# Counting degrees in a graph kernel: signs on ScalarE and one product of differences instead of one-hots on VectorE

## What was changed

`low_hot` (1 where the low bits equal the column, made by VectorE in bf16) becomes `low_sign`: ScalarE's Sign of column - low + 0.5, which is +1 from the edge's own column on and -1 ahead of it. The product accumulated in `psD` then holds sums of signs, each column's being that of its neighbour below plus twice the count of the edges that belong to it. After the attention VectorE copies the sums to SBUF, one fp32 product with a constant matrix `step_w` (half the difference of neighbours, with a wrap for column 0) turns them to counts, and `deg` is made from that. `step_w` is made at the start by five linked VectorE operations. ScalarE makes the four signs of a group ahead of its wait for the group's scores, once the previous group's degree products are done. The signal of the degree operands is split in two, one from each engine. `stage` is also cut to the part in use.

```diff
@@ -144,7 +144,7 @@
         src_i = sb("src_i", [P, NCOL], I32)
         dst_i = sb("dst_i", [P, NCOL], I32)
         bkt_b = sb("bkt_b", [P, NT], BF16)
-        low_b = sb("low_b", [P, NT], BF16)
+        low_c = sb("low_c", [P, NT])
         pair1 = sb("pair1", [P, NCOL, 2], I32)
 
 
@@ -213,10 +213,12 @@
         root = sb("root", [P, NS])
         dinv = sb("dinv", [P, NS])
 
-        stage = sb("stage", [P, 2, UNIT, D])
+        stage = sb("stage", [P, D])
         centre = sb("centre", [P, NS])
         hT = sb("hT", [D, 2, P])
-        low_hot = sb("low_hot", [P, GRP, P], BF16)
+        low_sign = sb("low_sign", [P, GRP, P], BF16)
+        step_w = sb("step_w", [P, P])
+        signs_n = sb("signs_n", [P, NS])
         bkt_hot = sb("bkt_hot", [P, GRP, NS], BF16)
 
         turned = [gotf[:, n * LANE:(n + 1) * LANE].rearrange("p (h c) -> p h c", h=2) for n in range(2)]
@@ -320,7 +322,10 @@
         s_shT = sem("skip_turned_kept")
         s_smm = sem("skip_product")
         s_tab = [[sem("table0_a"), sem("table0_b")], [sem("table1_a"), sem("table1_b")]]
-        s_hots = sem("degree_hots")
+        s_lows = sem("degree_signs")
+        s_bkts = sem("degree_buckets")
+        s_degs = sem("degree_signs_summed")
+        s_degc = sem("degree_counts")
         s_degmm = sem("degree_products")
         s_rows = sem("rows_loaded")
         s_rowf = sem("rows_float")
@@ -663,6 +668,12 @@
                     p = g % 2
                     G0 = i * GPI + g
 
+                    if not (first and g == 0):
+                        act.wait_ge(s_degmm, G0)
+                    for j in range(GRP):
+                        ins = nc.scalar.activation(low_sign[:, j, :], iota_b[:], ACT.Sign,
+                                                   bias=low_c[:, bass.ds(i * TPI + (g * GRP + j), 1)])
+                    ins.then_inc(s_lows, 1)
                     act.wait_ge(s_score, G0 + 1)
                     if not (first and g < 2):
 
@@ -793,7 +804,7 @@
                     if skip and g % 2 == 0:
                         if not (first and g == 0):
                             act.wait_ge(s_sT, b)
-                        nc.scalar.copy(stage[:, 0, 0, :], H[:, bass.ds(b, 1), :].rearrange("p a d -> p (a d)")
+                        nc.scalar.copy(stage[:], H[:, bass.ds(b, 1), :].rearrange("p a d -> p (a d)")
                                        ).then_inc(s_sstage, 1)
                     if skip and g % 2 == 1:
                         act.wait_ge(s_sT, b + 1)
@@ -992,9 +1003,10 @@
                     pe.wait_ge(s_hotT, G0 + 1)
                     turn_hot((g + 2) % 4, G0 + 2)
 
-                    pe.wait_ge(s_hots, G0 + 1)
+                    pe.wait_ge(s_lows, G0 + 1)
+                    pe.wait_ge(s_bkts, G0 + 1)
                     for j in range(GRP):
-                        mm = nc.tensor.matmul(psD[:, 0:NS], low_hot[:, j, :], bkt_hot[:, j, :],
+                        mm = nc.tensor.matmul(psD[:, 0:NS], low_sign[:, j, :], bkt_hot[:, j, :],
                                               start=False, stop=False, skip_group_check=True)
                     mm.then_inc(s_degmm, 1)
                     pe.wait_ge(s_msg, G0 + 1)
@@ -1087,6 +1099,8 @@
                 nc.tensor.transpose(psC[g // 4][:, g % 4 * P:g % 4 * P + T], rows_f[0:T, g, 0:2 * P:2],
                                     ident[0:T, 0:T]).then_inc(s_rowT, 1)
 
+            pe.wait_ge(s_degs, 1)
+            nc.tensor.matmul(psD[:, P:P + NS], step_w[:], signs_n[:], start=True, stop=True).then_inc(s_degc, 1)
             pe.wait_ge(s_pT[0], NS)
             pe.wait_ge(s_add[0], NT + 1)
             turn4(0)
@@ -1125,7 +1139,7 @@
                         pe.wait_ge(s_sstage, b + 1)
                         if not (first and g == 0):
                             pe.wait_ge(s_shT, b)
-                        nc.tensor.transpose(psA[0][0:D, 0:P], stage[:, 0, 0, :], ident[:]).then_inc(s_sT, 1)
+                        nc.tensor.transpose(psA[0][0:D, 0:P], stage[:], ident[:]).then_inc(s_sT, 1)
                     if skip and g % 2 == 1:
                         pe.wait_ge(s_shT, b + 1)
                         if not (first and g == 1):
@@ -1156,11 +1170,17 @@
                 nc.vector.memset(keys[n].bitcast(I32)[:, NCOL:LANE], NEVER)
 
             nc.vector.memset(bkt_b[:, NCOL:NT], 63.0)
-            v.link(nc.vector.memset(low_b[:, NCOL:NT], 255.0))
+            v.link(nc.vector.memset(low_c[:, NCOL:NT], 0.0))
             dve.wait_ge(s_iota, 5)
             nc.vector.tensor_scalar(ident[:], diff[:], 0.0, None, ALU.is_equal)
             nc.vector.tensor_scalar(ident_b[:], diff[:], 0.0, None, ALU.is_equal)
             nc.vector.tensor_copy(iota_b[:], iota_n[:])
+            v.link(nc.vector.tensor_scalar(step_w[:], diff[:], 1.0, -0.5, ALU.is_equal, ALU.mult))
+            v.link(nc.vector.scalar_tensor_tensor(out=step_w[:], in0=ident[:], scalar=0.5, in1=step_w[:],
+                                                  op0=ALU.mult, op1=ALU.add))
+            v.link(nc.vector.tensor_scalar(step_w[:, 0:1], diff[:, 0:1], float(1 - P), None, ALU.is_equal))
+            v.link(nc.vector.tensor_tensor(step_w[:, 0:1], step_w[:, 0:1], ident[:, 0:1], ALU.add))
+            v.link(nc.vector.tensor_scalar(step_w[:, 0:1], step_w[:, 0:1], 0.5, None, ALU.mult))
 
             for lev in range(ACROSS + 1):
                 ins = nc.vector.tensor_scalar(sign_i[:, lev:lev + 1], lane_i[:, 0:1], lev, 1, ALU.arith_shift_right,
@@ -1350,7 +1370,7 @@
                 nc.vector.tensor_reduce(flag[:, 0:1], dj[:, 0:NCOL], AX.X, ALU.add).then_inc(s_flagd, 1)
                 v.link(nc.vector.tensor_copy(bkt_b[:, 0:NCOL], di[:, 0:NCOL]))
                 v.link(nc.vector.tensor_scalar(di[:, 0:NCOL], dst_i[:], P - 1, None, ALU.bitwise_and))
-                v.link(nc.vector.tensor_copy(low_b[:, 0:NCOL], di[:, 0:NCOL]))
+                v.link(nc.vector.tensor_scalar(low_c[:, 0:NCOL], di[:, 0:NCOL], -1.0, 0.5, ALU.mult, ALU.add))
 
             dve.wait_ge(s_edges, 16 * 6)
             di = gotf[:, 0:LANE].bitcast(I32)
@@ -1465,11 +1485,6 @@
                         return nc.vector.tensor_scalar(hot_b[:, ahead, j, :], iota_b[:],
                                                        key_l[:, bass.ds(i * TPI + ((g + 3) * GRP + j), 1)], None, ALU.is_equal)
 
-                    def low_one_hot(j):
-
-                        return nc.vector.tensor_scalar(low_hot[:, j, :], iota_b[:],
-                                                       low_b[:, bass.ds(i * TPI + (g * GRP + j), 1)], None, ALU.is_equal)
-
                     def add(j):
 
                         if not (first and g < 2):
@@ -1490,7 +1505,7 @@
                     columns = bkt_b[:, bass.ds(i * TPI + g * GRP, GRP)].rearrange("p (c a) -> p c a", a=1)
                     nc.vector.tensor_tensor(
                         bkt_hot[:], iota_b[:, 0:NS].rearrange("p (a n) -> p a n", a=1).to_broadcast([P, GRP, NS]),
-                        columns.to_broadcast([P, GRP, NS]), ALU.is_equal)
+                        columns.to_broadcast([P, GRP, NS]), ALU.is_equal).then_inc(s_bkts, 1)
                     add(1)
                     dve.wait_ge(s_prod, G0 + 1)
                     if not (first and g < 2):
@@ -1499,14 +1514,10 @@
                     nc.vector.tensor_reduce(score[:, p, :], prod.rearrange("p t (h d) -> p (t h) d", d=DH),
                                             AX.X, ALU.add).then_inc(s_red, 1)
                     add(2)
-                    low_one_hot(0)
                     dve.wait_ge(s_red, G0 + 1)
                     nc.vector.tensor_scalar(score[:, p, :], score[:, p, :], -CLIP, CLIP, ALU.max, ALU.min
                                             ).then_inc(s_score, 1)
-                    low_one_hot(1)
                     add(3)
-                    low_one_hot(2)
-                    low_one_hot(3).then_inc(s_hots, 1)
                     if not (first and g == 0):
 
                         dve.wait_ge(s_hotp, G0)
@@ -1559,13 +1570,15 @@
 
 
             dve.wait_ge(s_degmm, NT // GRP)
-            nc.vector.tensor_scalar(deg[:], psD[:, 0:NS], 1.0, None, ALU.add).then_inc(s_degr, 1)
+            nc.vector.tensor_copy(signs_n[:], psD[:, 0:NS]).then_inc(s_degs, 1)
 
             dve.wait_ge(s_add[0], NT + 1)
             dve.wait_ge(s_xh, NS)
             weights = sums[:, :, D:MSG]
             v.link(nc.vector.tensor_scalar(weights, weights, 1e-8, None, ALU.add))
             v.link(nc.vector.reciprocal(weights, weights))
+            dve.wait_ge(s_degc, 1)
+            nc.vector.tensor_scalar(deg[:], psD[:, P:P + NS], 1.0, None, ALU.add).then_inc(s_degr, 1)
             dve.wait_ge(s_degroot, 1)
             nc.vector.reciprocal(dinv[:], root[:]).then_inc(s_dinv, 1)
             def residual_and_stats(n):
```

## The program it belongs to

```python
def gnn_ref(embeds, qW, kW, vW, rows, cols):          # attention over edges, 4 heads
    q = (embeds[rows] @ qW).reshape(e, HEADS, dh)
    k = (embeds[cols] @ kW).reshape(e, HEADS, dh)
    v = (embeds[cols] @ vW).reshape(e, HEADS, dh)
    scores = jnp.clip(jnp.einsum('ehd,ehd->eh', q, k), -10.0, 10.0)
    exp_s = jnp.exp(scores)
    norms = jax.ops.segment_sum(exp_s, rows, num_segments=nvar)[rows]
    w = exp_s / (norms + 1e-08)
    res = jax.ops.segment_sum(w[:, :, None] * v, rows, num_segments=nvar).reshape(nvar, d)
    return embeds + res

def gcn_conv(x, edge_index, W, b):
    src = jnp.concatenate([edge_index[0], loop])
    dst = jnp.concatenate([edge_index[1], loop])
    h = x @ W
    deg = jax.ops.segment_sum(jnp.ones_like(dst, dtype=h.dtype), dst, num_segments=n)
    dinv = jnp.where(deg > 0, jax.lax.rsqrt(deg), 0.0)
    norm = dinv[src] * dinv[dst]
    return jax.ops.segment_sum(h[src] * norm[:, None], dst, num_segments=n) + b

# x: 6250 x 96, src and dst: 106250 indices
h = jnp.maximum(_layernorm(x, axis=-1), 0.0)
x = x + gnn_ref(h, qW, kW, vW, src, dst)
h = jnp.maximum(_layernorm(x, axis=-1), 0.0)
x = x + mish(gcn_conv(h, stack([src, dst]), W_gcn, b_gcn) + h @ W_lin + b_lin)
```

## Where the time went without the edit

| | before |
|---|---|
| median of 3 runs | 2516.28 us (2513.39 to 2518.94) |
| profiled execution | 2512.55 us, span 2510.7 us, granted TensorE clock 0.595 |
| busy: TensorE, VectorE, ScalarE, GpSimd | 1469.4, 1612.5, 828.2, 1635.3 us |
| chain that ended last | GpSimd 47%, "issue" 25%, VectorE 15%, ScalarE 4%, TensorE 3% |
| attention stage | about 266 us to 1372 us of the span |

### Its profile

One profiled execution on the slowest core, in us unless ns is written; L12 is line 12 of the kernel. 1 busy time (PEld: TensorE's weight loads), 2 busy tenths in 40 slices (PEclk: granted clock), 3 DMA queues, 4 the chain that ended last, 5 costly groups with the idle time before them and its releaser, 6 DMA issues.

```text
span 2510.7 us, 44654 instructions
## 1 busy us (share of the span) xinstructions
PE 1469.4 (59%) x7701; PEld 1307.0 (52%) x7702; DVE 1612.5 (64%) x6538; ACT 828.2 (33%) x2576; POOL 1635.3 (65%) x1695
## 2 busy tenths in 40 slices
PE   0365677778777877878775545455555544444441
PEld 0133577777777777777665534444444433333331
DVE  9999777887787777787778544444444544343435
ACT  8742355555555555555443400000000000000003
POOL 0000677777777777777774277777777777777772
PEclk9966566666666576566676555555555555555555
DMA  2011322222222222222221111111111111111112
GB/s 57 8 40 46 94 75 75 75 76 76 75 75 77 77 75 77 77 76 76 78 76 47 51 40 39 39 39 39 39 39 39 39 39 39 40 39 39 39 39 52
DMA packets 91720, 140.59 MB, mean 56 GB/s; under 512 B 41200, under 2 KB 64112, under 8 KB 91664
## 3 DMA queue, kind: packets, MB, share of 16 engines
q0 software_dynamic: 67120, 124.14, 18.6%
q1 hardware_dynamic: 23552, 14.73, 2.0%
q10 hardware_dynamic: 992, 1.14, 0.1%
HBM read 128.85 MB, written 11.05 MB: 56 GB/s over the span
## 4 chain that ended last, share of the span: by engine, by line
POOL 47%; issue 25%; DVE 15%; ACT 4%; PE 3%; DMA 2%; ACTq 2%; DVEq 1%; POOLq 0%; SPq 0%
POOL arena L501 24%; POOL arena L485 22%; DVE arena L1210 4%; DVE arena L1211 4%; DVE sums L1447 2%; ACT arena L656 1%; DMA arena<-kv_table,partner 1%; DMA arena<-g_table,idx_ring 1%; PE psC L1120 1%; ACTq L650 1%; ACT src_i L699 1%; PE psC L1006 1%; ACTq L645 0%; PE psB L1079 0%; ACT arena L539 0%
## 5 line engine op out<-in xcount | busy, mean ns | idle before, releaser
L501 POOL DMA_INDIRECT arena<-g_table,idx_ring x832 | 790.2, 950 | 323.3 <-issue 250.7
L485 POOL DMA_INDIRECT arena<-kv_table,partner x832 | 823.7, 990 | 253.6 <-issue 248.5
L1120 PE MATMUL psC<-arena,hot 128*128 x1760 | 442.0, 433 | 445.2 <-SPq L428 328.7
L1447 DVE TENSOR_TENSOR sums<-sums,psC 128x100 f32 (+1 forms) x1760 | 441.5, 251 | 358.3 <-PE psC L1120 262.2
L1120 PEld LDWEIGHTS psC<-arena,hot 128*128 128x128 f32 x1760 | 391.6, 328 | 499.8 <-issue 499.8
L1006 PE MATMUL psC<-dst_i,hot 128*128 128x100 f32 x1760 | 375.2, 381 | 140.1 <-DVE dst_i L1518 138.8
L1006 PEld LDWEIGHTS psC<-dst_i,hot 128*128 128x128 f32 x1760 | 328.4, 279 | 164.3 <-issue 140.3
L977 PE MATMUL psB<-Q,hotT 128*128 x1768 | 381.3, 387 | 48.8 <-DVE src_i L1482 44.9
L977 PEld LDWEIGHTS psB<-Q,hotT 128*128 128x128 f32 x1768 | 350.3, 294 | 63.9 <-issue 63.0
L583 ACT COPY idx_ring<-pair 128x4 int32 (+1 forms) x208 | 39.9, 193 | 969.3 <-DMA arena<-g_table,idx_ring 969.3
L656 ACT COPY arena<-arena 128x192 f32 x880 | 244.1, 348 | 200.7 <-SPq L414 90.6
(11 more groups left out here) (220 smaller groups left out, 1451.7 us busy)
## 6 DMA issues: line engine op xcount, KB each, us to landing
arena<-kv_table,partner POOLq DMA_INDIRECT x832
arena<-g_table,idx_ring POOLq DMA_INDIRECT x832, 2.4
kv_table<-hot SPq DMA_DIRECT2D x10, 480.0 KB, 2.9
g_table<-arena SPq DMA_DIRECT2D x10, 240.0 KB, 2.3
out_x<-arena SPq DMA_DIRECT2D x4, 480.0 KB
list<-pair ACTq DMA_DIRECT2D x1, 832.0 KB, 3.4
rows<-list SPq DMA_DIRECT2D x1, 768.0 KB, 4.9
list<-arena SPq DMA_DIRECT2D x2, 208.0 KB
```

The lines of the kernel that those rows point to most:

```text
L485: nc.gpsimd.indirect_dma_start(out=kv_ring[:, n % RING, :], out_offset=None, in_=table, in_offset=bass.IndirectOffsetOnAxis(ap=partner[:, ...
L501: nc.gpsimd.indirect_dma_start(out=ring[:, n, :], out_offset=None, in_=table, in_offset=bass.IndirectOffsetOnAxis(ap=idx_ring[:, n % TPI:n ...
L1120: mm = nc.tensor.matmul(psC[p][:, j * D:(j + 1) * D], hot[:, g, j, :], row, start=True, stop=True)
L1447: nc.vector.tensor_tensor(at, at, psC[p][:, j * width:(j + 1) * width], ALU.add).then_inc(s_add[k], 1)
```

## Expected

The prediction took GpSimd's 832 gathers to bound the attention stage. Terms of +1.2 us at the start, +0.7 us behind the attention and -1.8 us behind the last gather summed to about zero: 2516 us, from 2507 to 2526 us.

## On the chip

New time over old: 0.9952, so close to no change.

The changed kernel takes 2503.05 us (median of five runs, 2500.16 to 2506.0) against 2515.23 us before in the same comparison: ratio 0.9952, 95% interval 0.9936 to 0.9967, so 12 us or 0.48% faster. The prediction was 2516 us with a lower bound of 2507.

What follows compares the result with a forecast made beforehand.

Steps and rivals of the forecast that it cites:

- removing the one-hots does not shorten the gathers by itself: Attention stage: VectorE's one-hots, 201.4 us busy, run beside the gathers, so removing them does not by itself shorten the stage.
- the excess could move either way, by the product's shift: Attention gathers: their length was the uncertain term, as the message product would move about 0.65 us earlier in its group.
- the term (33 us): Attention gathers: mean 0.99 us against a shortest near 0.95, an excess of 0.04 us times 832.
- one in every second group: Strongest opposing case: more gathers start inside the message product, giving 2526 us; slower by over 0.2% had chance 0.24.
- ScalarE has room for the signs: Attention: four signs per group take 0.9 us or less and fit ScalarE's idle time before each exponential.
- The groups at the engines' own pace: Behind the last gather: about five groups each lose one one-hot of about 0.16 us, two of them three more: -1.8 us.
- The ends: Ahead of the sort and behind the attention: added operations cost +1.2 us and +0.7 us.
- The five operations at the start: Ahead of the sort: five small linked VectorE operations, about 0.24 us from one to the next, add +1.2 us.
- the degree's longer way: Behind the attention: the degree's root waits for a copy, a product and the reciprocal of the weights: +0.7 us.

## Afterwards

### Why the prediction was wrong

**The main cause.** The change is 12 us faster because VectorE's four one-hots no longer stand between the query/key product and the message product. With the one-hots simply left out, and no signs, the kernel took 2491.77 us against 2516.57; with the one-hots put back beside the signs it took 2521.55. The gain comes in two parts, each read as the mean of two traces of each kernel. Up to the 193rd of 220 groups GpSimd's gathers set the length of the attention, and this stretch fell by 6.1 us (951.8 to 945.7). A gather that starts while VectorE's message product runs is held until that product ends: one that starts 0.1 to 0.2 us into it takes 250 to 350 ns longer, one that starts after about 0.5 us nothing. Taking the one-hots away moves the product against the gathers, and the excess over the median length fell in this stretch from 29.9 and 35.2 us to 26.7 and 28.3; the other 1 us is the median gather, 949 ns in one trace of the kernel before and 946 in the others, and no work of the change. In the last 28 groups VectorE, ScalarE and TensorE set the pace, and there the shorter cycle itself counts: 157.0 us fell to 151.4. The added work at the start and behind the attention gave back under 2 us.

**That removing the one-hots does not shorten the gathers by itself: the failed step.** The prediction had no gain for the gathers in its sum, because GpSimd waited for nobody in the profile (253.6 us idle, 248.5 of it for nothing the profile shows). That reading holds, and the idle time did not change. But the gathers' own length depends on what VectorE does beside them. The low one-hots themselves hardly hold a gather: the 155 and 150 gathers that started beside one, in the two traces before, were 5 and 3 ns longer in the mean. They decide where the operations fall that do. With the same four one-hots moved behind the message product the excess over the whole stage was 23.5 us, against 24.2 with none.

**That the excess could move either way, by the product's shift.** The prediction saw the term (33 us) and the shift, and gave it no sign. It counted gathers that start inside the product, and feared more of them: one in every second group where it saw one in three before. There were already 127 and 129 in 220 groups before, and a few more after, 138 and 134. But most start later in it: in the first pair of traces 74 in the third tenth of a microsecond, where before 50 started in the second. The count alone misses the cost; how much of the product is left has to be read with it. The median shift of the product was 0.44 us (3.26 to 2.82 us from the query/key product), not 0.65. What came of it is a balance of gains and losses. The kernel's loop takes four groups in a pass. Up to the 193rd group the excess of the gathers that started in the fourth group of a pass fell from between 16 and 17 us to 8, and in the second group it rose from 1 to between 7 and 8. Only about 2 us of the 4.5 that the stage's whole excess lost stood beside the message product; nearly as much stood beside the bucket one-hot, another operation that holds gathers (4.4 to 2.6 us in the mean), which the prediction did not name.

**That ScalarE has room for the signs.** It has in three groups of every four, and has not in one. The signs were put at 0.9 us or less for four; they take 1.28 us:

```profile
907.72 1.28 ACT L674 ACTIVATE low_sign<-iota_b,low_c 128x128 bf16<-128x128 bf16 x4
...
908.63 0.17 DVE L1518 TENSOR_SCALAR src_i<-src_i 128x16 f32<-128x16 f32 x1
908.89 0.20 ACT L681 ACTIVATE dst_i<-src_i 128x16 f32<-128x16 f32 x1
```

ScalarE's busy time between 400 and 600 us rose from 104.11 to 150.99 us. In three groups of each pass of the loop the message product starts 2.82 us after the query/key product, as early as in the kernel without one-hots and without signs. In the first group of a pass ScalarE comes late from the pass before: it stands idle for about 2 us and then makes the signs ahead of the exponential that the message product waits for. There the product starts after 4.67 us, where it took 3.55 before and 3.57 without one-hots and signs. All of VectorE's wait at this point, which grew from about 14 us to 91.6, lies in these first groups. So the mean from query/key product to message product fell by 0.06 us only, while the kernel without one-hots and without signs shortened it by 0.34. The changed kernel is 11 us above that kernel, of which the added operations at the start and behind the attention explain under 2, and the first stretch of the attention 6 to 8. Two buffers for the signs left the time at a ratio of 0.9953, so it is not the wait for the degree products that costs. Making the signs of a first group at another place of ScalarE's queue was not tried.

**The groups at the engines' own pace: the other term that was mis-sized.** The prediction had about five groups behind the last gather, each with a cycle shorter by one one-hot of 0.16 us, and -1.8 us in all. Such groups are 28, not five: from the 193rd on, the other engines fall behind the gathers. From one message product to the next within a pass it took 4.27 and 4.34 us there before, and 4.06 and 4.02 after. The saving for each group was of the size expected, or somewhat over it, and the stretch gained 5.6 us. The one-hots are the cause here too: with them put back beside the signs it took 155.2 us again, and with none, or with all four behind the message product, 150.9. The scatter between two traces of one kernel is 2 to 3 us.

**The ends.** The five operations at the start were put at +1.2 us and cost 1.15; the degree's longer way was put at +0.7 and cost 0.5. Both steps were right.

**What causes the hold.** With the product cut to one tile of four, and order, waits and ScalarE's copies kept, the gathers' excess over their median length fell from between 31 and 33 us to 16.8, and gathers more than 0.2 us into the product's start were held no more. In the changed kernel 108 of 119 gathers that started at the product ended 0.81 to 0.83 us after its end, so it is the product's end that frees them. Two other operations with both inputs in SBUF hold gathers in the same way, the bucket one-hot (bf16, 0.36 us) and the addition of H to X (0.25 us); the query/key product, of the same shape as the message product but with one input in PSUM, holds none. The Trainium skill, in "SBUF — State Buffer", section "Who interferes with whom", says that "a DVE instruction with two SBUF inputs contends with a GpSimd instruction that reads SBUF". The Trainium skill, in "SBUF — State Buffer", section "Summary: rules for kernel authors", adds that the second of the two to issue is blocked until the first has finished. The traces here agree that it is the operations with two inputs in SBUF that hold a gather, and for as long as they still run. A gather that starts up to 0.1 us ahead of such an operation is held by it as well, so its start is not yet the moment that counts. That this moment is the read of its index column was not tried. The Trainium skill, in "SBUF — State Buffer", section "Who interferes with whom", also names tensor_scalar among the operations that can take the shared ports; the 3 to 5 ns beside the bf16 low one-hots show little of it here.

### What to carry to other kernels

An engine that waits for nobody can still be slowed by its neighbour: compare the mean with the median of its instructions, and set the long ones against what runs beside them; a fixed distance from the end of one to the end of the other shows a hold. Where VectorE operations with two SBUF inputs run beside gathers that GpSimd issues, their place in the cycle counts as much as VectorE's work, so it is worth trying to queue work behind them rather than ahead of them. Ask for each stretch of a stage which engine sets its pace: here it changed at the 193rd group, long before the last gather. And free time on another engine is worth only what lies at that place of its queue, in every group of the loop: the signs fitted in three groups of four, and in the first group of a pass they gave back more than the one-hots had freed there.

### What the runs showed of the hardware

The median gather differed by 3 ns between executions of one unchanged kernel (949 and 946 ns in the attention, 947 and 944 in the convolution), which moves the span by about 5 us. Four Sign activations of 128x128 took 1.28 us where four copies of 128x192 took 1.11 us. TensorE's granted clock was higher in the profiled executions of the kernels with signs and without the low one-hots, 0.625 to 0.633 of full speed, than in those without signs, 0.595 to 0.606; between 400 and 600 us of the first two traces it was 0.64 before and 0.72 after, both means over times at 1.2 and at 2.4 GHz. Why is open; it is not what carries the gain, since the kernel without low one-hots ran at 0.600 and was the fastest of all.
